# Where the sync engine issues the loads of the experts' weights: in the routing stage's program, instead of behind the last store of the second sweep

### What is the reference?

```
x = x + L0_gnn(layernorm(x), ...)          # 3125 rows of 256, 50000 edges
x = x + L0_ffn(layernorm(x), ...)
x = x + L1_gnn(layernorm(x), ...)          # messages, segment sum, GRU cell
x = x + L1_ffn(layernorm(x), W1, b1, Wg, bg, Wd, bd)

def L1_ffn(xf, W1, b1, Wg, bg, Wd, bd):    # C 256, HID 1024, E 8
    H = gelu(xf @ W1 + b1)
    probs = softmax(H @ Wg + bg)
    assign = argmax(probs)
    for e in range(8):
        y = H @ Wd[e] + bd[e]
        out = out + where(assign == e, probs[:, e] * y, 0)
```

### What was edited?

The wait for the last GRU cell and the nine issues (eight of `Wd`, one of `bd`) leave the sync engine's program of layer1, and a sync program with the same nine issues, and no wait, is added to the block of the routing stage.

```diff
@@ layer1, sync engine
             turns(sp, turn, 5, tail=2)
-            sp.wait_ge(mix_step, 3 * NB)
-            for e in range(NE1):
-                sp.dma_start(m.Wd[:, e, :, :], io["Wd"][e].rearrange("(c p) d -> p c d", p=P)).then_inc(m.wd_in, 16)
-            sp.dma_start(m.bd, io["bd"].rearrange("(o e) d -> o e d", o=1).broadcast_to([P, NE1, D])
-                         ).then_inc(m.wd_in, 16)
             sp.wait_ge(stored, 32 * NB)
@@ route
     with nc.Block() as block:
+        @block.sync
+        def _(sp):
+            for e in range(NE1):
+                sp.dma_start(m.Wd[:, e, :, :], io["Wd"][e].rearrange("(c p) d -> p c d", p=P)).then_inc(m.wd_in, 16)
+            sp.dma_start(m.bd, io["bd"].rearrange("(o e) d -> o e d", o=1).broadcast_to([P, NE1, D])
+                         ).then_inc(m.wd_in, 16)
+
         @block.vector
```

### What does the profiler show before the change?

How to read it: one execution, slowest core, us unless ns; L and a number is a source line. 1 busy time by engine, 2 the same in 40 slices (tenths; PEclk the granted TensorE clock), 3 DMA queues, 4 the chain that set the end, 5 groups by cost and what they waited for, 6 DMA issues and landing times. The chain is left out here.

```text
span 1493.0 us, 27228 instructions
## 1 busy us (share of the span) xinstructions
PE 1264.6 (85%) x8452; PEld 1109.5 (74%) x8452; DVE 580.9 (39%) x2028; ACT 337.8 (23%) x969; POOL 912.9 (61%) x940
## 2 busy tenths in 40 slices
PE   2657889988988888837899999999999999239997
PEld 2635667766776767627899999999999998238886
DVE  6433454545554554423233334334333332041221
ACT  1300122222222222330012222222222234102221
POOL 4577777777777775017778777777777730013443
PEclk9966798889999998975669999999999999759999
DMA  3322222222222211024333444434434421635552
GB/s 108 98 74 52 53 53 54 56 58 57 52 57 57 56 52 46 12 86 119 100 95 107 131 121 131 130 113 127 130 112 128 129 63 70 222 113 164 179 189 99
DMA packets 85136, 143.87 MB, mean 96 GB/s; under 512 B 32417, under 2 KB 56940, under 8 KB 84944
## 3 DMA queue, kind: packets, MB, share of 16 engines
q0 software_dynamic: 37504, 102.29, 23.8%
q1 hardware_dynamic: 44282, 37.57, 7.7%
q10 hardware_dynamic: 3286, 3.20, 0.7%
HBM read 117.10 MB, written 25.49 MB: 96 GB/s over the span
## 5 line engine op out<-in xcount | busy, mean ns | idle before, releaser
L571 POOL DMA_INDIRECT region<-h_table,src_now x392 | 393.8, 1005 | 138.9 <-issue 108.9
L571 POOL DMA_INDIRECT work<-g_table,src_now x392 | 385.2, 983 | 118.7 <-issue 113.5
L605 PE MATMUL ps<-region 128*128 128x48 f32 x1568 | 217.9, 295 | 32.5 <-DVE region L676 23.4
L598 PE MATMUL ps<-work 128*128 128x128 f32 x784 | 161.0, 329 | 96.8 <-DMA work<-g_table,src_now 75.7
L605 PEld LDWEIGHTS ps<-region 128*128 128x128 f32 x1568 | 209.1, 213 | 37.9 <-DVE region L676 23.8
L598 PEld LDWEIGHTS ps<-work 128*128 128x128 f32 x784 | 117.9, 212 | 138.9 <-DMA work<-g_table,src_now 97.1
L699 DVE TENSOR_TENSOR region<-region,ps 128x128 f32 x392 | 113.0, 288 | 230.2 <-PE ps L598 181.1
L891 PE MATMUL ps<-work 128*128 128x256 f32 x400 | 123.6, 465 | 2.6 <-ACT work L1008 2.6
L1746 PE MATMUL ps<-region,work 128*128 x512 | 116.5, 381 | 0.0
L705 DVE TENSOR_TENSOR region<-region,ps 128x96 f32 x98 | 25.0, 255 | 223.5 <-PE ps L608 219.0
L891 PEld LDWEIGHTS ps<-work 128*128 128x128 f32 x400 | 91.3, 240 | 17.9 <-issue 3.0
(11 more groups left out here) (235 smaller groups left out, 1770.2 us busy)
## 6 DMA issues: line engine op xcount, KB each, us to landing
rows<-work SPq DMA_DIRECT2D x25, 512.0 KB, 3.1
region<-in_Wd SPq DMA_DIRECT2D x8, 1024.0 KB, 11.8
work<-g_table,src_now POOLq DMA_INDIRECT x392, 2.5
region<-h_table,src_now POOLq DMA_INDIRECT x392, 2.8
h_table<-work SPq DMA_DIRECT2D x25, 128.0 KB, 1.8
rows<-x SPq DMA_DIRECT2D x25, 128.0 KB, 3.7
x<-in_x ACTq DMA_DIRECT2D x1, 3072.0 KB
g_table<-work SPq DMA_DIRECT2D x5, 320.0 KB, 2.5
```

Of the source, the lines that this page charges most:

```text
L571: g.indirect_dma_start(self.ring[:, j, :], None, self.table, bass.IndirectOffsetOnAxis(ap=self.m.src_now[:, j:j + 1], axis=0)).then_inc(se ...
L598: mm = pe.matmul(m.ps[:, k % 2, (j % SG) * P:(j % SG + 1) * P], self.ring[:, j, :], m.hot0[:, j % (2 * SG), :], start=True, stop=True)
L605: pe.matmul(m.ps[:, k % 2, c * GWIN:(c + 1) * GWIN], self.ring[:, j, c * P:(c + 1) * P], m.hot1[:, j, :], start=(j % SG == 0), stop=(j % S ...
```

### What were the times without the change?

| | before |
|---|---|
| median of 3 runs | 1495.14 us (1490.67 to 1496.13) |
| the profiled execution, its own time | 1494.75 us |
| its span | 1493.0 us |
| TensorE busy | 1264.6 us, 85% |
| GpSimd busy | 912.9 us, 61% |
| VectorE busy | 580.9 us, 39% |
| ScalarE busy | 337.8 us, 23% |
| mean load over all DMA engines | 96 GB/s |

### What was expected?

The prediction took the sync engine's own program, its nine load issues, to bound layer1's end. Routing would start 19.1 us earlier, loads hidden under it: 1495.14 - 19.1 = 1476.0 us, range 1472 to 1485 us.

### Did it help?

Change in run time: -1.3%.

| | before | with the change |
|---|---|---|
| median | 1495.39 us (1490.67 to 1496.13, 4 runs) | 1471.99 us (1471.10 to 1472.16, 4 runs) |
| ratio, 95% interval | | 0.9868 (0.9842 to 0.9895) |
| profiled execution, its own time | 1494.75 us | 1471.93 us |
| span | 1493.0 us | 1470.2 us |
| TensorE busy | 1264.6 us | 1257.1 us |

The median fell by 23.4 us, 1.3%; the forecast was 19.1 us, to 1476.0 us.

What follows compares the result with a forecast made beforehand.

Steps and rivals of the forecast that it cites:

- Step 1: At layer1's end the block ends when the sync engine's nine issues end, at 1305.63 us; VectorE idles 23.22 us.
- Step 2: At layer1's end the last store's landing, 1286.5 us, then holds the block; routing starts near 1287.0 us, 19.1 us earlier.
- Step 3: Under routing the loads take 30.0 us and land near 1317.0 us, 5 us ahead of the experts' first transposes.
- Step 4: Around routing and experts: slower loads or queued row fetch exceed 5 us slack; code wait of 11.4 us gives 1487 us.
- Step 5: From the experts' first transposes on nothing changes, so the whole 19.1 us stays, giving 1476.0 us.
- The way to a slower kernel: Code waits at starts of routing and experts: 22.8 us against 19.1 saved, 1499 us; chance of over 0.5% slower 0.02.
- the time in front: Before layer1's last store: taken as unchanged, with that store issued at 1283.60 us and the median at 1495.14 us.

### Why the direction and the main step of the forecast were right, and where the remaining us came from

**Main cause.** At layer1's end the sync engine still had nine loads of 1 MB to issue, and a block is over only when every engine's program is. In the kernel before, 22.52 us passed from the issue of the last store to routing's first operation, with VectorE idle; with the issues moved into routing's own block 3.07 us passed. That is 19.45 us. With no loads in the program at all 3.08 us passed. The wait for the last GRU cell, which left the stage together with the issues, cost nothing: the first issue began 0.05 us after the store's issue had ended (1284.08 against 1283.60 + 0.43 us). The changed kernel, timed twice against the old one, was 23.4 us and 19.6 us faster by the medians, 19.3 us over all runs.

**Step 1, the block ends with the last issue, not with the last landing: right.** With four of the nine loads put back the time from last store to routing was 7.58 us, the four issues' 6.62 us and little more, though the loads themselves take 6.4 to 13.4 us to land. With all nine at the old place but half of the bytes it was 10.20 us. The Trainium skill, Perfetto Trace Analysis, section "DMA Instruction — HWDGE (DVE, Sync)", says that the window reported for such an instruction ends when its descriptors are made and the sequencer is free again, and leaves the movement of the data out. The trace agrees: bd's issue lasts 2.92 us and its data land 11.4 us after its start.

**Step 2, what holds the block after the change is the landing of the last store: right.** In the trace of the changed kernel this is what the sync engine waits for at the end of the stage (waits from 1275 to 1310 us; us in total, times, longest):

```profile
SPq L1237 <- DMA rows<-x: 2.2, 1, 2.2
```

The kernel before has no such wait there. The sum agrees: 1279.04 + 2.6 to 2.9 us for the landing (2.6 us in the trace without loads, 2.9 us in that of before) + 0.5 us gives 1282.1 to 1282.4 us; routing began at 1282.11 us. The forecast of 3.4 us for this stretch was 0.3 us too long. No run took this wait away.

**Step 3, the loads fit under routing: right.** The forecast had 30.0 us from first issue to last landing and 5 us of slack. Measured were 1299.85 + 11.4 - 1282.06 = 29.2 us, and 1317.51 - 1311.25 = 6.3 us. Without any loads the kernel took 1470.88 us, with them 1470.87 us on the same chip, and routing's length was 29.4 us in both.

**Step 4, a part may be given back by slower loads, a row fetch behind them, or code that waits behind the full queue: did not happen.** VectorE's first routing operation came 0.05 us after the sync engine's first issue, and the stretch from it to the experts' first transposes grew by 0.14 us. The first row fetch was issued at 1312.71 us, 1.5 us behind the last landing, so no fetch had to queue behind a load. The way to a slower kernel, two code waits of 11.4 us each, showed nothing of itself.

**Step 5, "from there on the stage experts is the same": missed by 1.0 us.** From its first transposes to the last send it took 143.49 us before and 144.53 us after. The first windows of this stage show it. In the kernel before (us, five busy times, PEclk, DMA share, GB/s) the granted clock rises from 0.50, the level of 1.2 GHz, to 1.00, that of 2.4 GHz, near 1347.4 us, 6.0 us behind the first transposes:

```profile
1346.00:1347.00 1.00, 1.00 (x4) 0.82 (x3) 0.00 (x0) 0.42 (x1) 0.00 (x0) 0.50 0.24 97
1347.00:1348.00 1.00, 1.00 (x6) 0.83 (x5) 0.00 (x0) 0.00 (x0) 0.00 (x0) 0.80 0.00 0
```

In the changed kernel it rises near 1325.0 us, 7.5 us behind them:

```profile
1323.00:1324.00 1.00, 1.00 (x3) 0.77 (x3) 0.00 (x0) 0.17 (x1) 0.00 (x0) 0.50 0.04 15
1324.00:1325.00 1.00, 1.00 (x4) 0.79 (x3) 0.00 (x0) 0.00 (x0) 0.00 (x0) 0.51 0.00 0
1325.00:1326.00 1.00, 1.00 (x6) 0.89 (x5) 0.00 (x0) 0.00 (x0) 0.00 (x0) 1.00 0.00 0
```

Of the 1.04 us, 0.63 us is the later second fetch (3.06 us between the first two groups of transposes, 2.43 us before), and 0.42 us the first product, 4.94 us against 4.52 us. The same two terms account for all six traces (us):

| kernel | second transposes behind the first | clock at 2.4 GHz, behind the first transposes | first product | first transposes to last send | without the two terms |
|---|---|---|---|---|---|
| old place, half the bytes | 2.26 | 4.5 | 3.87 | 142.66 | 136.53 |
| half of the loads put back | 2.44 | 6.0 | 4.50 | 143.48 | 136.54 |
| before | 2.43 | 6.0 | 4.52 | 143.49 | 136.54 |
| changed | 3.06 | 7.5 | 4.94 | 144.53 | 136.53 |
| changed, once more | 2.78 | 7.6 | 5.11 | 144.43 | 136.54 |
| no loads | 3.15 | 8.8 | 5.52 | 145.21 | 136.54 |

The first product runs in part at 1.2 GHz, and it is the longer the later the clock rises. Loads beside the routing are not needed for any of this: without a single load the stretch was the longest of the six. Why the second row fetch lands up to 0.9 us later, and the clock rises up to 4.3 us later, in some executions is open.

**The term that was off: the time in front.** The forecast took the median of 1495.14 us as it stood and subtracted 19.1 us. The measured 1472.0 us is 4 us lower. In the two traces the last store was issued 4.56 us earlier with the change, in code that is the same. That part is not shown to be an effect of the change, and the runs speak against it: in six traces this issue came anywhere between 1275.7 and 1283.6 us, and a kernel with all nine loads at the old place, but half the bytes, had it at 1276.7 us. The difference is also there long before. This is the first of the 25 stores of x in the kernel before:

```profile
810.95 0.42 SPq L1253 DMA_DIRECT2D rows<-x  x1
```

And in the changed kernel:

```profile
806.42 0.43 SPq L1253 DMA_DIRECT2D rows<-x  x1
```

The two are 4.53 us apart, and from there to the last store's issue both need the same time, 472.65 and 472.62 us. So it arose before 811 us, over 470 us ahead of the edited code. The kernel before itself ran from 1488.7 to 1497.8 us. The three runs on which the forecast rested have a median some 4 us above that of all thirteen. What makes single executions differ in front was not isolated, and neither was why the old kernel's thirteen runs spread over 9.1 us and the changed kernel's eight over 3.3 us.

### What carries over to other kernels?

A load issued "early", at the end of a stage, delays the barrier by its issue time, though nobody waits for its data: look at the issuing engine's own row in the timeline, and put the issue behind the barrier if the next stage is longer than the transfer. Price such an issue by what is queued ahead of it: a row of 1 MB loads costs the issuing engine nearly the transfer time, here 21.5 of 30 us, less what still flies at the end. And before the forecast of a gain of 1% is set against a median, compare the spread of the old kernel's runs with the gain; a seam between two operations shows the effect apart from the rest: in the three traces with no load in front of the barrier it was 3.06 to 3.08 us, while the last store's issue moved by 0.5 us among them and by 7.9 us over all six.

### What did the runs show of the hardware that had not been expected?

- The issue time of a 1024 KB load depends on what is queued: 0.39 us for the shortest with an empty queue in the changed kernel, 2.9 us in the middle of the row; the load of bd took 2.92 us behind loads of 1024 KB and 1.42 us behind loads of 512 KB. The median of the eight issues of Wd was 2.9 us at 1024 KB each and 0.68 us at 512 KB each: half the bytes, a quarter of the issue time. When the last issue ended, 2.74 MB were still to move in the first case and 2.77 MB in the second, so a fixed amount seems to fit into the queue, and in the smaller row it is a larger part of the whole.
- The Trainium skill, DMA: Bandwidth & Descriptors, section "Issuing engines are not separate DMA queues", calls the sequencer's time to start a DMA usually small relative to the DMA. Here it was 2.9 us of 11.8 us for one load, and 21.5 us of 30 us for the row of nine; the measurement decides for such a row.
- Transfers at 348 GB/s into `region` did not slow the routing, VectorE's and TensorE's work on `work`, by anything measurable: 29.42 us of routing with them, 29.41 us without.
